# A graph layer and an expert layer on one core: strips on two queues, first product spread over every second step

**Profiler page.** One profiled execution on the slowest core, in us unless ns is written; L12 is line 12 of the kernel. 1 busy time (PEld: TensorE's weight loads), 2 busy tenths in 40 slices (PEclk: granted clock), 3 DMA queues, 4 the chain that ended last, 5 costly groups with the idle time before them and its releaser, 6 DMA issues.

```text
span 378.6 us, 7563 instructions
## 1 busy us (share of the span) xinstructions
PE 347.1 (92%) x2613; PEld 262.2 (69%) x2613; DVE 295.6 (78%) x571; ACT 120.2 (32%) x231; POOL 54.6 (14%) x102
## 2 busy tenths in 40 slices
PE   1888797999798968999999999999999999999995
PEld 1677674666454534346766888888888888888884
DVE  7582599998676673988689688888888888888764
ACT  5799235642244210267760311203012030120000
POOL 5000000000000000035280505022050320500000
PEclk9999998999898998899999999999999999999999
DMA  8962112222222223000300003011030110000033
GB/s 175 232 212 77 27 31 61 62 68 72 65 66 70 69 66 118 3 0 0 118 0 2 1 2 113 0 49 67 0 113 2 51 63 2 0 2 3 31 118 124
DMA packets 23812, 22.06 MB, mean 58 GB/s; under 512 B 15978, under 2 KB 16775, under 8 KB 23776
## 3 DMA queue, kind: packets, MB, share of 16 engines
q1 hardware_dynamic: 23360, 21.06, 19.9%
q10 hardware_dynamic: 416, 0.53, 0.7%
HBM read 12.77 MB, written 2.56 MB: 41 GB/s over the span
## 4 chain that ended last, share of the span: by engine, by line
PE 81%; ACT 4%; DVE 4%; issue 4%; SPq 2%; DMA 2%; DVEq 2%; ACTq 0%
PE ps_g L1130 12%; PE ps_g L1309 10%; PE ps_g L1311 10%; PE ps_g L1310 10%; PE ps_w L1181 5%; PE ps_g L1233 3%; PE ps_g L1115 3%; SPq L426 2%; PE ps_a L1309 2%; PE ps_a L1311 2%; PE ps_a L1310 2%; PE ps_w L1311 2%; PE ps_w L1310 2%; PE ps_w L1309 2%; DMA late<-counts 2%
## 5 line engine op out<-in xcount | busy, mean ns | idle before, releaser
L1005 DVE SCALAR_TENSOR_TENSOR x_sb<-ps_g,weight_s,x_sb 125x256 f32<-125x256 f32 (+1 forms) x142 | 75.2, 547 | 19.5 <-PE ps_g L1311 18.4
L808 DVE TENSOR_TENSOR split<-places,keys 125x756 f16<-125x756 int16 (+4 forms) x119 | 73.2, 682 | 17.1 <-PE ps_w L1181 15.1
L1130 PE MATMUL ps_g<-late,r_sb 125*128 125x512 f32 (+3 forms) x120 | 57.6, 587 | 9.9 <-DMA late<-counts 6.6
L1309 PE MATMUL ps_g<-wb_hi,places 128*128 128x256 f16 x212 | 57.8, 273 | 0.1
L1311 PE MATMUL ps_g<-wb_hi,r_sb 128*128 128x256 f16 x212 | 57.8, 273 | 0.0
L1310 PE MATMUL ps_g<-wb_lo,places 128*128 128x256 f16 x212 | 57.8, 273 | 0.0
L1181 PEld LDWEIGHTS ps_w<-split 125*128 125x128 f16 x476 | 30.8, 100 | 22.9 <-DVE split L808 14.0
L1181 PE MATMUL ps_w<-split 125*128 125x125 f16 x476 | 38.5, 222 | 7.9 <-DVE split L808 7.0
L1309 PE MATMUL ps_g<-wb_hi,split 128*128 128x256 f16 x142 | 38.7, 273 | 0.0
L1310 PE MATMUL ps_g<-wb_lo,split 128*128 128x256 f16 x142 | 38.7, 273 | 0.0
L1311 PE MATMUL ps_g<-wb_hi,split 128*128 128x256 f16 x142 | 38.7, 273 | 0.0
(11 more groups left out here) (229 smaller groups left out, 679.4 us busy)
## 6 DMA issues: line engine op xcount, KB each, us to landing
stage<-in_L_ffn_W_exp_dram SPq DMA_DIRECT2D x8, 1024.0 KB, 5.4
late<-counts SPq DMA_DIRECT2D x95, 58.6 KB
x_sb<-in_x_dram SPq DMA_DIRECT2D x5, 448.0 KB, 12.2
out_dram<-x_sb SPq DMA_DIRECT2D x10, 224.0 KB
w_sb<-in_L_gnn_W_dram SPq DMA_DIRECT2D x2, 512.0 KB, 11.6
out_dram<-x_sb ACTq DMA_DIRECT2D x10, 26.0 KB
b_sb<-in_L_gnn_b_dram SPq DMA_DIRECT2D x1, 250.0 KB
x_sb<-in_x_dram ACTq DMA_DIRECT2D x1, 208.0 KB
```

The costliest lines, as they stand in the source:

```text
L808: nc.vector.tensor_tensor(hot[hot_at(stage, p)][:, 0:n, :].rearrange("p c (k x j) -> p c k x j", k=SEGS, j=2), places_of(windows[s], n), k ...
L1005: nc.vector.scalar_tensor_tensor(out=x_sb[:, i, a:z], in0=bank[0:R, at:at + z - a], scalar=weight_s[:, expert_of(u), i:i + 1], in1=x_sb[:, ...
L1130: g = nc.tensor.matmul(ps_g[:, a:z], r_sb[:, i, c * 128:(c + 1) * 128], a_t[i % 3][:, a - c * SW:z - c * SW], start=opens, stop=False, ski ...
L1309: nc.tensor.matmul(out_cols, hi_x, wb_hi[par][:, q, k, :], start=(opens and k == 0), stop=False, skip_group_check=True)
```

**Old kernel.**

| What | Value |
|---|---|
| median of 3 runs | 379.41 us (379.27 to 382.98) |
| profiled execution, own time | 380.37 us |
| its span | 378.6 us |
| TensorE busy | 347.1 us (92%) |
| VectorE busy | 295.6 us (78%) |
| ScalarE busy | 120.2 us (32%) |
| GpSimd busy | 54.6 us (14%) |
| mean granted TensorE clock | 0.976 of full |

**Reference program.**

```python
h   = relu(layernorm(x) @ W1 + b1) @ W2 + b2          # 512 -> 256 -> 512
agg = segment_sum(h[dst], src, num_segments=1250)     # row = src, col = dst
x   = x + h + agg
z   = layernorm(x)
w   = thresholded_softmax(z @ Wg + bg, sigmoid(z @ Wt + bt) * 0.25)
x   = x + sum_e w[:, e] * (z @ We[e] + be[e])
```

**Patch.** Three things are changed. From group 14 on, ScalarE's queue sends the second strip of each group, right after ScalarE's copy; before that SyncE sends both. Groups 2, 3 and 4 get one unrolled step ahead of their loop, on a stage of buffers of its own. The ten tiles of the first product stand behind every second step, so that they reach to group 12, and the aggregation of tiles 0 and 1 is placed in groups 13 to 17. ScalarE's pieces of the table of places, its bias work and VectorE's raise to the bias are moved to match.

```diff
-    FIXED = ((1, 2, (6, 6)), (2, 1, (4, 4)))
+    FIXED = ((1, 2, (6, 6)), (2, 1, (4, 4)), (3, 1, (6,)), (4, 1, (5,)), (5, 1, (4,)))
...
-        NORM_AT = {0: 2, 1: 4, 2: 5, 3: 6, 4: 7}
-        RSTD_AT = {1: 0, 3: 1, 5: 2, 6: 3, 7: 4}
+        SLOT_STEPS = 2
+        SLOTTED = 13
+        RSTD_AT = {1: 0, 4: 1, 8: 2, 12: 3, 16: 4}
...
-        LAST_SLOT = {2: 0, 4: 1, 5: 2, 6: 3, 7: 4, 8: 5, 9: 6}
+        ACT_MOVES = 14
...
+        def last_step_of(g):
+            return g + sum(n for end, n, parts in FIXED if end <= g + 1)
...
+        def move(eng, g, strip, begun):
+            q = g % RINGS
+            for s, a, z, tile, at in MOVES[g]:
+                if s == strip:
+                    if tile > begun[0]:
+                        begun[0] = tile
+                        eng.wait_ge(g_done, tile - 2)
+                        eng.wait_ge(a_summed, max(tile - 3, 1))
+                    eng.dma_start(a_t[tile % 3][at:at + z - a, :].rearrange("p (h l) -> p h l", h=HI),
+                                  counts[q][SHIFT + a * HI:SHIFT + z * HI, s * LO:(s + 1) * LO]).then_inc(win_moved[q], 16)
...
             for g in range(NG):
                 sp.wait_ge(win_out, g + 1)
-                for s, a, z, tile, at in MOVES[g]:
...
-                    sp.dma_start(a_t[tile % 3][at:at + z - a, :].rearrange("p (h l) -> p h l", h=HI),
+                move(sp, g, 0, begun)
+                if g < ACT_MOVES:
+                    move(sp, g, 1, begun)
...
             for k in range(SLOTS):
                 if k + MOMENTS_AHEAD < TILES:
                     moments(k + MOMENTS_AHEAD)
+                else:
+                    table(1 + PIECES_AHEAD + k + MOMENTS_AHEAD - TILES)
+                if k == 6:
+                    bias_sides()
                 if k > 0:
                     rectified(k - 1)
-                if k + XTS < TILES:
-                    turned(k + XTS)
-                if k in LAST_SLOT:
-                    block_out(LAST_SLOT[k])
+                for step in range(SLOT_STEPS * k, SLOT_STEPS * (k + 1)):
+                    if step in ended:
+                        block_out(ended[step])
+                    if step == SLOT_STEPS * k and k + XTS < TILES:
+                        turned(k + XTS)
...
+            for g in range(first_out, NG):
                 block_out(g)
+                if g >= ACT_MOVES:
+                    act.wait_ge(win_out, g + 1)
+                    move(act, g, 1, begun)
...
-            RAISE_AT = {10: 0, 13: 1}
+            RAISE_AT = {11: 0, 17: 1}
...
-            def next_slot():
+            def slot_behind(step):
+                k = step // SLOT_STEPS
+                if k * SLOT_STEPS == step and k < SLOTS:
...
-                    pieces.setdefault(begins[i] + min(n, 4), []).append((i, n))
+                    g = LAST[i] + LAG + min(n, 4)
+                    if i == 0:
+                        g = SLOTTED + n // 3
+                    if i == 1:
+                        g = SLOTTED + 2 + n // 2
+                    pieces.setdefault(g, []).append((i, n))
```

More of the change, by code:

```diff
@@ L63, in gnn_moe @@
     FRONT = max(behind for g, parts, behind in LOOP)
-    PADS = max(n * sum(parts) for g, n, parts in FIXED) + 2 * max(sum(parts) + behind for g, parts, behind in LOOP)
+    PADS = max(n * sum(parts) for end, n, parts in FIXED) + 2 * max(sum(parts) + behind for g, parts, behind in LOOP)
     CHUNKS = FRONT + CH + PADS
@@ L314, in fixed_of @@
         def fixed_of(g):
-            return next(((n, tuple((0, m) for m in parts)) for end, n, parts in FIXED if g < end), (0, ()))
+            n, parts = next(((n, parts) for end, n, parts in FIXED if g < end), (0, ()))
+            return n, tuple((s, m) for s in range(len(windows_of(g))) for m in parts)
         def loop_of(g):
@@ L415, in _ @@
             load_expert(1)
-            begun = 2
+            begun = [2]
             for g in range(NG):
-                q = g % RINGS
                 sp.wait_ge(win_out, g + 1)
-                for s, a, z, tile, at in MOVES[g]:
[L422 to L425, removed]
-                    sp.dma_start(a_t[tile % 3][at:at + z - a, :].rearrange("p (h l) -> p h l", h=HI),
-                                 counts[q][SHIFT + a * HI:SHIFT + z * HI, s * LO:(s + 1) * LO]).then_inc(win_moved[q], 16)
+                move(sp, g, 0, begun)
+                if g < ACT_MOVES:
+                    move(sp, g, 1, begun)
             sp.wait_ge(we_lo_done, 1)
@@ L567, in table, with bias_sides @@
                                      scale=1.0).then_inc(places_ready, 1)
+            def bias_sides():
+                act.wait_ge(b1_in, 32)
+                nc.scalar.activation(b1_all[:, :], b1_all[:, :], ACT.Copy, scale=-1.0).then_inc(b1_ready, 1)
+                for c in range(KC):
+                    nc.scalar.activation(b1_wide[:, c, :], ones[:, 0:R], ACT.Copy, scale=b1_col[:, c:c + 1]).then_inc(b1_ready, 1)
             load_rest(0, 0, 2)
@@ L591, in _ @@
             turned(3)
+            ended = {last_step_of(g): g for g in range(SLOTTED)}
             for k in range(SLOTS):
@@ L623, in high_blocks @@
                     nc.scalar.activation(hi[:, T1:T4 + 1, :, :], t_sum[:, :, :, :], ACT.Copy, scale=WSCALE).then_inc(wb_hi_done, 1)
-            for g in range(max(LAST_SLOT.values()) + 1, NG):
+            begun = [2]
+            first_out = 1 + max(g for g in range(SLOTTED) if last_step_of(g) < SLOT_STEPS * SLOTS)
+            for g in range(first_out, NG):
                 block_out(g)
-                if PIECES_AHEAD + g - max(LAST_SLOT.values()) < PIECES:
-                    table(PIECES_AHEAD + g - max(LAST_SLOT.values()))
+                if g >= ACT_MOVES:
+                    act.wait_ge(win_out, g + 1)
+                    move(act, g, 1, begun)
+                if 1 + PIECES_AHEAD + MOMENTS_AHEAD + g - first_out < PIECES:
+                    table(1 + PIECES_AHEAD + MOMENTS_AHEAD + g - first_out)
                 if g in (38, 40, 42):
@@ L825, in compare @@
                     stage = stage + 1
-                    first_norm(NORM_AT[g] - f)
+                    first_norm(last_step_of(g) - f)
                 parts = loop_of(g)
@@ L863, in raise_to_bias @@
                 dve.wait_ge(b1_ready, 1 + KC)
-                dve.wait_ge(r_scaled, TILES)
+                dve.wait_ge(r_scaled, z)
                 nc.vector.tensor_tensor(r_sb[:, a:z, :], r_sb[:, a:z, :], b1_all[:, :].unsqueeze(1).broadcast_to([R, z - a, C]),
                                         ALU.max).then_inc(r_ready, 1)
-            RAISE_AT = {10: 0, 13: 1}
+            RAISE_AT = {11: 0, 17: 1}
             SUM_AT = {5: T1, 6: T3, 7: T2, 8: T4}
@@ L872, in _ @@
                 compare(g)
-                if g in NORM_AT:
-                    first_norm(NORM_AT[g])
+                first_norm(last_step_of(g))
                 if g in SUM_AT:
@@ L1138, in _ @@
             pe.reg_mov(turn_reg, 1)
-            slot = [0]
-            def next_slot():
[L1143 to L1147, removed]
+            def slot_behind(step):
+                k = step // SLOT_STEPS
+                if k * SLOT_STEPS == step and k < SLOTS:
+                    if k == 0:
+                        turn_x(2)
+                        turn_x(3)
                     hidden(k)
@@ L1150, in next_slot @@
                         turn_x(k + XTS)
-                slot[0] = k + 1
             def self_entries(g):
@@ L1190, in count @@
                     stage = stage + 1
-                    next_slot()
+                    slot_behind(last_step_of(g) - steps + f)
                 with pe.Fori(0, pe.value_load(wtab[0:1, NG + g:NG + g + 1])):
@@ L1195, in _ @@
             pe.wait_ge(self_ready, 4)
-            begins = [LAST[i] + LAG for i in range(TILES)]
             pieces = {}
@@ L1199, in _ @@
                 for n in range(len(cuts)):
-                    pieces.setdefault(begins[i] + min(n, 4), []).append((i, n))
+                    g = LAST[i] + LAG + min(n, 4)
[4 more added lines that the diff above has]
+                    pieces.setdefault(g, []).append((i, n))
+            assert last_step_of(SLOTTED - 1) >= SLOT_STEPS * (SLOTS - 1)
             for g in range(NG):
@@ L1205, in _ @@
                                      skip_group_check=True).then_inc(win_done, 1)
-                    next_slot()
+                    slot_behind(last_step_of(g))
                 else:
```

**Forecast.** From about 27 to 145 us, SyncE's strip queue, VectorE's comparisons and TensorE's counting were taken to set the pace in turns. Gains of 3 + 3.5 + 3.3 = 9.8 us gave 369.5 us, range 364.5 to 375.5.

**After the run.** Change in run time: -3.5%.

The changed kernel takes 367.9 us (median of 4 runs, 366.18 to 369.26) against 381.01 us (median of 4, 379.27 to 382.98) for the kernel before on the same chip: a ratio of 0.9652, 95% interval 0.9576 to 0.9728. The span of the profiled execution fell from 378.6 to 366.7 us, its own time is 368.55 us. TensorE is busy for 342.5 us (93%), VectorE for 296.9 us (81%), ScalarE for 120.3 us (33%); the mean granted clock is 0.985.

A forecast was written before the change was run, and what follows sets the result against it.

The forecast's parts named there:

- early term: 30 to 50 us: spread tiles and own buffers let VectorE and TensorE run together, 3 us of 3.9 us gained.
- middle term: TensorE's waits for strips, around 90 to 100 and 116 us: half the strips from group 14 on ScalarE gain 3.5 us.
- end term: Copy at 136.33 us to its strip's landing: without the backlog 3.8 us instead of 7.1 us, 3.3 us less.
- counter-case: Issues hold ScalarE 0.77 us, copies come late, TensorE waits 0.3 us in each of 40 groups: 381 us; within 1% 0.10.

**Why the prediction was right, and where its steps were not.**

The forecast was 369.5 us (364.5 to 375.5), faster, 9.8 us below the 379.4 us known then; measured were 367.9 against 381.0 us, 13.1 us less. The direction holds, and the gain came in two of the three places. Of the sum, 3 us early + 3.5 us in the middle + 3.3 us at the end, only the last term was sized rightly; the first was too small, the second did not come, and a fourth was missing.

The terms are read at four marks in TensorE's timeline: the start of tile 2's aggregation (the early term up to there), of the rest of tile 8's (the last work that needs no late strip; the middle term up to there), of tile 9's, which needs the last strip (the end term), and of the second product.

**Main cause.** The largest part of the gain is the second step of groups 2 to 4 on buffers of its own. Before, that step waited until TensorE had read the first from the same buffers, 8.95, 2.31 and 1.98 us of VectorE's time. With these loops put back alone the kernel took 374.4 instead of 367.9 us, and the aggregation of tile 2 began 5.8 us later. The other two parts cost less when put back alone: 371.2 us with all strips on SyncE's queue, and 370.6 us with the first product's tiles behind consecutive steps (1.4 to 2.0 us at a like granted clock). The three prices, 6.5, 3.2 and 2.7 us, make up 12.4 of the 13.1 us.

**The early term failed in its size.** The forecast took 3 us, out of the 3.9 us for which TensorE stood still in 30 to 50 us. Without the second queue the early gain is 9.1 us, with it 6.4 us. TensorE's idle time was too small a measure, and VectorE's waits of 13.2 us too large a one: what VectorE could not do then stood in its way later, when it was busy for 10.0 of every 10 us from 50 to 80 us and TensorE, waiting for it, idled for another 1.6 us in 60 to 70 us at a mean clock of 0.83. With the loops put back, 8.6 us of VectorE's waits cost 5.8 us at tile 2. A stall of the engine that becomes the bottleneck afterwards is paid there. The stretches of the kernel before (length; busy time of PE, PEld, DVE, ACT, POOL; clock; DMA):

```profile
...
50.00:60.00 10.00, 9.63 (x93) 7.39 (x90) 10.00 (x14) 5.80 (x14) 0.00 (x0) 1.00 0.18 45
60.00:70.00 10.00, 8.38 (x60) 5.24 (x60) 10.00 (x14) 4.90 (x10) 0.00 (x0) 0.83 0.22 55
70.00:80.00 10.00, 9.87 (x71) 5.67 (x68) 10.00 (x17) 6.54 (x13) 0.00 (x0) 1.00 0.28 71
...
```

**The middle term did not come.** The forecast gave 3.5 us for waits for strips, 2.6 and 1.6 us among them; a third of 1.55 us, ahead of 135.13 us, makes them 5.8 us. They went with the second queue, and others of nearly the same sum came: TensorE waited 0.77, 0.76, 1.31 and 2.02 us for ScalarE's copies, 5.5 us with two shorter waits. From tile 2 to tile 8's rest the changed kernel is 0.9 us slower in its trace; with all strips left on SyncE's queue, tile 8's rest comes 3.3 us earlier, at 127.41 us. The forecast's own counter-case, an issue that holds ScalarE for 0.77 us, was true in its mechanism (0.78 us measured) but not in its reach: in the trace TensorE waits only near groups where ScalarE has another job too, a 0.88 us piece of the table of places or a 1.91 us conversion of weights. With ScalarE sending only from group 20 on, behind most pieces, the kernel took 363.9 us; at a like granted clock it is 1.3 to 1.7 us ahead of the changed kernel, and the rest of these 4.0 us goes with the clock.

By the Trainium skill, DMA: Bandwidth & Descriptors, section Issuing engines are not separate DMA queues, starting DMAs from several engines saves only the time that the sequencer takes to start them. The trace agrees: the last strip lands in 1.91 us before and 2.12 us after, and what the second queue gains at the end is the backlog of 0.77 us issues.

**The end term was right, but not that the rest stays unchanged.** From tile 8's rest to tile 9 the time fell from 7.6 to 4.2 us, 3.4 us where 3.3 us were forecast. The copy at 136.33 us, from which the forecast counted, is the last but one and not the last; from the same copy to the landing of the last strip it is 7.1 us before and 3.7 us after (130.84 to 134.56 us), where 3.8 us were forecast. Behind it the forecast took the work as unchanged; from tile 9 to the second product the same work fell from 12.2 to 8.9 us. Before, TensorE stood still for 4.0 us ahead of tile 9, and the granted clock was 0.83 on average in 140 to 150 and in 150 to 160 us, a mix of its 1.2 and 2.4 GHz levels; after, the wait is 0.6 us and the clock stays at 1.00. The second queue alone, on the kernel before, gave both: 4.2 and 8.9 us. TensorE's timeline and the stretches of the kernel before:

```profile
...
135.13 1.10 PE L1130 MATMUL ps_g<-late,r_sb 125*128 125x512 f32 x2 [1.55 <-issue]
...
143.80 2.41 PE L1130 MATMUL ps_g<-late,r_sb 125*128 125x512 f32 x4 [4.00 <-DMA late<-counts]
...
```

```profile
...
140.00:150.00 10.00, 6.20 (x18) 3.18 (x19) 5.31 (x9) 0.00 (x0) 0.00 (x0) 0.83 0.39 125
150.00:160.00 10.00, 9.42 (x29) 4.60 (x29) 8.36 (x14) 2.60 (x4) 0.00 (x0) 0.83 0.01 2
...
```

By the Trainium skill, TensorE: Matmul & The Clock Gate, Part 1, the throttled state is the default and activity releases it. The trace agrees in that the clock is 0.83 behind the 4.0 us standstill and 1.00 behind 0.6 us; how long it stays low differs between the kernels (last section).

So the 12.2 us up to the second product are 6.4 - 0.9 + 3.4 + 3.3 us, where 3 + 3.5 + 3.3 us were forecast; the misses partly cancel, so that it is in part luck how near the forecast came. What each of the moved smaller pieces (table of places, bias work, places of tiles 0 and 1) gives by itself was not tried, and why the clock falls where it does stays open.

**What to carry to other kernels.**

A loop whose steps reuse one buffer ties producer and consumer together; look at the idle time of the engine that becomes the bottleneck later, since unrolling one step onto a free buffer can give back more than the consumer's idle time shows. Sending DMAs from a second engine removed a backlog here, but each issue is time of that engine: move them only where it has no second job in the same period, and count what stands behind its copies. A standstill ahead of dense matrix work can cost nearly its own length again in the clock: here 3.3 us behind 4.0 us, though in the changed kernel with all strips on one queue only 1.4 us behind 4.06 us.

**What the runs showed of the hardware that was not expected.**

- The clock behind a like standstill differs. After 4.0 us in the kernel before, the mean granted clock was 0.68 to 0.89 in each 4 us from 142 to 158 us, though TensorE was busy throughout from 146 to 154 us; with the changed kernel's strips all on one queue, after 4.06 us, it was 0.57 in 134 to 138 us and 1.00 from then on, only the first product was slow (3.41 instead of 1.96 us), and tile 9 to the second product took 10.3 instead of 12.2 us.
- The clock also fell where no wait was longer than 0.8 us: in the changed kernel the mean is 0.66 in 70 to 80 us, behind two groups of counting with waits of 0.77 and 0.76 us, and the product of two 512-column pieces then took 2.02 us instead of 1.08 us.
- An issue of a strip takes the same on both queues, 772 ns on SyncE's and 782 ns on ScalarE's (medians).
